# Edge scores in a graph-attention phase: types marked, masked and normalised on GpSimd, three types placed by predicated copies

### What does this kernel compute?

```python
for t in range(T_ITER):                      # T_ITER = 4
    ...                                      # q, k, v from [x_loc, xc, pl * pc]
    edge_score = jnp.zeros(adj.shape, jnp.float32)
    for i in range(n_types):                 # four types are used, i = 1..4
        if types >> i & 1 == 1:
            w1, w2 = (wes[i - 1, :d], wes[i - 1, d:])
            s = (q @ w1)[:, :, None] + (k @ w2)[:, None, :]
            edge_score = edge_score + jnp.where(adj == i, s, 0.0)
    e = jnp.where(edge_score > 0, edge_score, ALPHA * edge_score)   # ALPHA = 0.2
    logits = jnp.where(adj_pos, e, jnp.float32(-9000000000000000.0))
    prob = jax.nn.softmax(logits, axis=-1)
    message = jnp.einsum('bij,bjd->bid', prob, v)
    x_ctx = _lin(jnp.concatenate([xc, message], axis=-1), w_mu, b_mu)
```

### What does the change do?

VectorE no longer takes types 3 and 4 from PSUM and no longer marks types, adds `no_edge` or multiplies by the inverse sum. ScalarE lifts all four types into SBUF. GpSimd masks type 1, adds `no_edge` (prescaled by 1/ALPHA, now ahead of the leaky step), normalises the probabilities, sets the weight columns (which was ScalarE's) and marks the types from a copy of `adj`: for the first turn in the set-up block, for later turns ahead of each turn's scores. VectorE puts the other three types in place with predicated copies: type 4 over type 3 (whose mark is "3 or more"), then type 2 and that result into `edge`. VectorE's order inside a half-round changes with it: the first group `a` of the pair is taken to its maximum, then `ac` of the other pair's first group, then the second group `b`, its type 2 included.

```diff
 # set-up block, new
+            @block.gpsimd
+            def _(pool):
+                pool.wait_ge(big_in, 16 * len(loads2))
+                for s in range(NS):
+                    pool.tensor_copy(adj_now[s][:, :, :], adj[:, s * EB:(s + 1) * EB, :]).then_inc(adj_ok, 1)
+                for s in range(NS):
+                    pool.wait_ge(adj_ok, s + 1)
+                    mark_types(pool, s)
+                pool.wait_ge(types_ok, types(0, NS - 1))
+        def mark_types(pool, s):
+            for m in range(TYPES):
+                pool.tensor_scalar(is_type[s][:, m, :, :], adj_now[s][:, :, :], float(m + 1), None, ALU.is_ge if m == 2 else ALU.is_equal).then_inc(types_ok, 1)
+            pool.tensor_scalar(no_edge[s][:, :, :], adj_now[s][:, :, :], 0.0, NO_EDGE / ALPHA, ALU.is_le, ALU.mult).then_inc(types_ok, 1)
 # ScalarE: order beside the other pair
-                    for s in scores[:1]:
-                        lift(i, t_scores, s)
+                    lift(i, t_scores, scores[0], 0)
                     for s in other:
                         keep_probT(i, t - 1, s)
-                    for s in scores[1:]:
-                        lift(i, t_scores, s)
-                    for s in other:
-                        set_columns(i, t, s)
+                    lift(i, t_scores, scores[0], 1)
+                    for two in range(2):
+                        lift(i, t_scores, scores[1], two)
                     for s, o in zip(scores, other):
+                        keep_v(i, t, o)
                         exp(i, t_scores, s)
-                        keep_v(i, t, o)
 # GpSimd, main block (ON_POOL = 1)
-                        pool.tensor_tensor(scored[s][:, :, 0:2, :], lifted[s][:, :, :, :], is_type[s][:, :, 0:2, :], ALU.mult)
-                        pool.tensor_tensor(half[s][:, :, :, :], scored[s][:, :, 0:2, :], scored[s][:, :, 2:4, :], ALU.add).then_inc(half_ok, 1)
+                def base(i, t, s):
+                    pool.wait_ge(lifted_ok, 2 * round_(i, t, s) - 1)
+                    pool.tensor_tensor(lifted[s][:, 0:ON_POOL, :, :], lifted[s][:, 0:ON_POOL, :, :], is_type[s][:, 0:ON_POOL, :, :], ALU.mult)
+                    one = lifted[s][:, 0, :, :]
+                    pool.tensor_tensor(edge[s][:, :, :], one, no_edge[s][:, :, :], ALU.add).then_inc(base_ok, 1)
+                def to_prob(i, t, s):
+                    pool.wait_ge(inv_ok, round_(i, t, s))
+                    pool.tensor_tensor(prob[s][:, :, :], prob[s][:, :, :],
+                                       inv_sum[s][:, :].unsqueeze(2).to_broadcast([S, EB, S]), ALU.mult).then_inc(prob_ok, 1)
+                def scores(i, t, pair):
+                    for s in pair:
+                        base(i, t, s)
+                    for s in pair:
+                        to_prob(i, t, s)
+                    if t is not LAST:
+                        for s in pair:
+                            pool.wait_ge(c_raw, round_(i, t, s))
+                            pool.sem_inc(columns_due, 1)
+                            set_columns(i, t + 1, s)
+                def next_turn(i):
+                    for s in range(NS):
+                        set_columns(i, 0, s)
+                        pool.tensor_copy(adj_now[s][:, :, :], adj[:, bass.ds((i * NS + s) * EB, EB), :]).then_inc(adj_ok, 1)
+                    for s in range(NS):
+                        pool.wait_ge(adj_ok, turn(i, s))
+                        pool.sem_inc(adj_due, 1)
+                        mark_types(pool, s)
 # VectorE
+                def pick(i, t, s, into, m):
+                    dve.sem_inc(lift_seen, 1)
+                    dve.copy_predicated(into, is_type[s][:, m, :, :].bitcast(i32), lifted[s][:, m, :, :]).then_inc(picked_ok, 1)
                 def beside(i, t_scores, scores, t, other, first=False):
-                    for s in scores:
-                        late_types(i, t_scores, s)
+                    a, b = scores
                     if not first:
-                        update(i, t - 1, other)
+                        message(i, t - 1, other[0])
+                    pick_second(i, t_scores, a)
+                    if not first:
+                        message(i, t - 1, other[1])
+                    pick_last(i, t_scores, a)
+                    if not first:
+                        context(i, t - 1, other)
+                    pick_both(i, t_scores, a)
                     for s in other:
                         multiply(i, t, s)
-                        if first:
-                            mark_types(i, s)
-                    for s in scores:
-                        to_max(i, t_scores, s)
-                    for s, o in zip(scores, other):
-                        keep_ac(i, t, o)
-                        to_prob(i, t_scores, s)
+                    relu(i, t_scores, a)
+                    to_max(i, t_scores, a)
+                    keep_ac(i, t, other[0])
+                    pick_second(i, t_scores, b)
+                    pick_last(i, t_scores, b)
+                    pick_both(i, t_scores, b)
+                    relu(i, t_scores, b)
+                    keep_ac(i, t, other[1])
+                    to_max(i, t_scores, b)
+                    for s in scores:
+                        invert(i, t_scores, s)
```

More of the change, by code:

```diff
@@ L120, in edge_phase @@
         xg, plT, mT, xcT, xctxT, msgT = (per(n, [D, ET]) for n in ("xg", "plT", "mT", "xcT", "xctxT", "msgT"))
-        is_type, scored = per("is_type", [S, EB, TYPES, S]), per("scored", [S, EB, TYPES, S])
-        lifted, half = per("lifted", [S, EB, 2, S]), per("half", [S, EB, 2, S])
-        no_edge, edge, logit, prob, probT = (per(n, [S, EB, S]) for n in ("no_edge", "edge", "logit", "prob", "probT"))
+        is_type, lifted = per("is_type", [S, TYPES, EB, S]), per("lifted", [S, TYPES, EB, S])
+        adj_now, edge, logit, prob, probT = (per(n, [S, EB, S]) for n in ("adj_now", "edge", "logit", "prob", "probT"))
+        no_edge = per("no_edge", [S, EB, S])
         v_tok, ac = per("v_tok", [S, EB, D]), per("ac", [S, EB, 2 * TYPES])
@@ L142, in edge_phase, with types @@
                   (w_cbT[:, :, :], a["w_cbT"].rearrange("(c p) o -> p c o", p=D))]
-        small_in, big_in = sem("small_in"), sem("big_in")
+        ON_POOL, PICKS = 1, 3
+        small_in, big_in, adj_ok, types_ok = (sem(n) for n in ("small_in", "big_in", "adj_ok", "types_ok"))
+        def types(i, s):
+            return i * (NS * (TYPES + 1)) + (s + 1) * (TYPES + 1)
+        def mark_types(pool, s):
+            for m in range(TYPES):
+                pool.tensor_scalar(is_type[s][:, m, :, :], adj_now[s][:, :, :], float(m + 1), None, ALU.is_ge if m == 2 else ALU.is_equal)                    .then_inc(types_ok, 1)
+            pool.tensor_scalar(no_edge[s][:, :, :], adj_now[s][:, :, :], 0.0, NO_EDGE / ALPHA, ALU.is_le, ALU.mult).then_inc(types_ok, 1)
         q_lin_raw, q_lin_ok, q_step, q_ok = (sem(n) for n in ("q_lin_raw", "q_lin_ok", "q_step", "q_ok"))
@@ L251, in _ @@
                 dve.sem_inc(xc_ok, NS)
[L254 to L259, removed]
+        (x_ok, pl_raw, pl_ok, combined_raw, group_done, pc_raw, m_ok, v_raw, v_ok, ac_ok, c_raw, lifted_ok,
+         lift_seen, masked_ok, summed_ok, base_ok, picked_ok, relu_ok, max_ok, exp_ok, inv_ok, prob_ok, probT_raw, probT_ok,
+         msg_raw, msg_ok, mu_raw, xctx_ok, columns_ok, columns_due, adj_due) = signals.take_all(
+            "x_ok pl_raw pl_ok combined_raw group_done pc_raw m_ok v_raw v_ok ac_ok c_raw lifted_ok "
+            "lift_seen masked_ok summed_ok base_ok picked_ok relu_ok max_ok exp_ok inv_ok prob_ok probT_raw probT_ok "
+            "msg_raw msg_ok mu_raw xctx_ok columns_ok columns_due adj_due")
         def turn(i, s):
@@ L267, in xc_count @@
             return i * ((T_ITER + 1) * NS) + t * NS + (NS + s + 1)
-        def types(i, s):
-            return i * (NS * (TYPES + 1)) + (s + 1) * (TYPES + 1)
         def round_(i, t, s):
@@ L345, in _ @@
             def _(act):
-                def set_columns(i, t, s):
-                    act.activation(w_vac[s][:, :, :, D:VAC], edge_w[:, :, bass.ds(t * B + i * (NS * EB) + s * EB, EB), :]
-                                   .rearrange("p c b m -> p b c m"), ACT.Copy).then_inc(columns_ok, 1)
                 def keep_v(i, t, s):
@@ L355, in keep_v, with lift @@
                                    ACT.Copy).then_inc(v_ok, 1)
-                def lift(i, t, s):
+                def lift(i, t, s, two):
                     act.wait_ge(c_raw, round_(i, t, s))
-                    for b in range(EB):
-                        for m in range(2):
-                            ins = act.activation(lifted[s][:, b, m, :], PS[:, X[s], (b * 2 + m) * S:(b * 2 + m + 1) * S],
+                    for m in (2 * two, 2 * two + 1):
+                        for b in range(EB):
+                            ins = act.activation(lifted[s][:, m, b, :], PS[:, (X, Y)[two][s], (b * 2 + m % 2) * S:(b * 2 + m % 2 + 1) * S],
```

(107 more changed lines are left out.)

### Where does the old version spend its time?

How to read it: one execution, slowest core, us unless ns; L and a number is a source line. 1 busy time by engine, 2 the same in 40 slices (tenths; PEclk the granted TensorE clock), 3 DMA queues, 4 the chain that set the end, 5 groups by cost and what they waited for, 6 DMA issues and landing times. The chain is left out here.

```text
span 1719.5 us, 33075 instructions
## 1 busy us (share of the span) xinstructions
PE 1346.9 (78%) x10056; PEld 968.4 (56%) x10056; DVE 1197.7 (70%) x3112; ACT 758.6 (44%) x2595; POOL 638.3 (37%) x873
## 2 busy tenths in 40 slices
PE   4786877877848889999985566559999997884995
PEld 2665656666635566666664344325555555763774
DVE  3787777878746678888872877558888884443554
ACT  1443443433427668777872333323333322341441
POOL 0442433424411112212111455535454532655663
PEclk8998999999979999999997677669999997897998
DMA  5000000000069991000000133531111203112334
GB/s 181 1 0 1 0 0 0 0 0 0 0 141 204 204 207 18 0 0 0 0 0 16 52 109 114 150 96 68 52 71 49 73 25 102 40 38 68 82 88 156
DMA packets 136426, 103.34 MB, mean 60 GB/s; under 512 B 27142, under 2 KB 127498, under 8 KB 134050
## 3 DMA queue, kind: packets, MB, share of 16 engines
q1 hardware_dynamic: 131810, 93.98, 22.4%
q0 software_dynamic: 4544, 8.47, 1.5%
HBM read 43.63 MB, written 59.70 MB: 60 GB/s over the span
## 5 line engine op out<-in xcount | busy, mean ns | idle before, releaser
L428 POOL TENSOR_TENSOR scored<-lifted,is_type 128x512 f32<-128x512 f32 x64 | 81.3, 1271 | 302.5 <-ACT lifted L362 302.4
L939 ACT ACTIVATE weight<-PS,head_nmax 128x128 f32<-128x128 f32 x512 | 145.2, 385 | 17.1 <-DVE head_nmax L1072 17.1
L1811 PE MATMUL PS<-x3T,diag 128*128 128x256 f32 x512 | 143.3, 403 | 3.7 <-DVE x3T L1932 3.6
L1869 ACT ACTIVATE diag<-ident,decay 128x128 f32<-128x128 f32 x256 | 86.4, 393 | 109.1 <-PE PS L1811 84.8
L1925 DVE SCALAR_TENSOR_TENSOR grown<-x3T,decay_now,PS 128x256 f32<-128x256 f32 x256 | 111.6, 477 | 22.4 <-POOL decay_now L1757 7.4
L369 ACT ACTIVATE prob<-logit,neg_max 128x128 f32<-128x128 f32 x128 | 50.0, 392 | 174.5 <-DVE neg_max L482 174.5
L303 PE MATMUL PS<-ident,ac 128*128 128x128 f32 x512 | 72.6, 293 | 58.5 <-ACT v_tok L354 58.5
L1811 PEld LDWEIGHTS PS<-x3T,diag 128*128 128x128 f32 x512 | 90.2, 196 | 21.1 <-issue 4.1
L1932 DVE TENSOR_SCALAR x3T<-PS 128x512 f32<-128x512 f32 x128 | 88.3, 690 | 17.3 <-PE PS L1811 11.2
L1072 DVE TENSOR_REDUCE head_nmax<-PS 128x4 f32<-128x512 f32 x128 | 85.2, 679 | 21.3 <-PE PS L800 21.3
L303 PEld LDWEIGHTS PS<-ident,ac 128*128 128x128 f32 x512 | 60.5, 148 | 68.7 <-DVE ac L458 63.1
(11 more groups left out here) (343 smaller groups left out, 3725.7 us busy)
## 6 DMA issues: line engine op xcount, KB each, us to landing
rows_d<-no_row SPq DMA_DIRECT2D x7, 3640.0 KB, 43.2
x_part<-xn_d SPq DMA_DIRECT2D x16, 1024.0 KB, 4.7
xn_d<-xn_high SPq DMA_DIRECT2D x32, 256.0 KB, 2.7
xn_d<-xn_low SPq DMA_DIRECT2D x32, 256.0 KB, 3.1
xnT<-rows_d SPq DMA_DIRECT2D x78, 65.0 KB, 1.9
gateT<-y_d SPq DMA_DIRECT2D x16, 256.0 KB, 5.7
rows_d<-no_row SPq DMA_DIRECT2D x1, 3705.0 KB, 42.7
xT<-in_xT SPq DMA_DIRECT2D x1, 2048.0 KB, 9.9
```

What stands on the lines that cost most here:

```text
L428: pool.tensor_tensor(scored[s][:, :, 0:2, :], lifted[s][:, :, :, :], is_type[s][:, :, 0:2, :], ALU.mult)\
L939: ins = act.activation(weight[s][:, n, :], PS[:, 4 + 2 * s + r % 2, j * S:(j + 1) * S], ACT.Exp, bias=head_nmax[s][:, n:n + 1])
L1811: mm = pe.matmul(PS[:, bank(j, g), (g % 2) * DI:(g % 2 + 1) * DI], diag[:, j % DIAGS, g, :], state[(j - 1) % RING][:, g, :], start=False, ...
L1869: ins = act.activation(diag[:, j % DIAGS, g, :], ident[:, :], ACT.Copy, scale=decay[:, g, bass.ds(c * STEPS + j, 1)])
```

### What were the times without the change?

| | before |
|---|---|
| median of three runs | 1721.33 us |
| profiled execution, its own time | 1721.26 us |
| its span in the profile | 1719.5 us |
| TensorE busy (matmul) | 1346.9 us, 78% |
| VectorE busy | 1197.7 us, 70% |
| ScalarE busy | 758.6 us, 44% |
| GpSimd busy | 638.3 us, 37% |
| granted TensorE clock, mean | 0.903 |

### What happened to the run time?

New time over old: 1.0114, so slower.

The kernel became slower: 1739.85 us after (median of five runs, 1734.03 to 1743.51) against 1721.67 us before (median of five), a ratio of 1.0114 with a 95% interval of 1.0092 to 1.0135. That is 18.2 us more, where 18 us less had been forecast.

What follows compares the result with a forecast made beforehand. It took no engine as full in the edge phase, where a loop through VectorE closes every 11.6 us. Gains of 8 and 20 us less 10 us of set-up gave 18 us less, 1703 us, between 1684 and 1728.

Steps and rivals of the forecast that it cites:

- The turn's start: Start of each turn: without VectorE's type marks the first scores end about 5 us sooner, 20 us over four turns.
- Later turns, where the marks should just hide: Later turns' starts: GpSimd's marks hide behind the last tail, barely, so no cost was put in the sum.
- The steady half-rounds: Edge phase: the 11.6 us loop falls to about 11.3 us, 0.3 us gained over some 28 half-rounds, 8 us.
- the transposes would move up: Steady half-rounds: first group's ac no longer waits for the second group's logits, so TensorE's transposes start about 1.4 us earlier.
- Moving the normalising to GpSimd, which I had charged: Steady half-rounds: the second group's normalising product takes 0.68 us on GpSimd instead of 0.42 on VectorE.
- The set-up: Before the first block can end, GpSimd does 4 copies and 20 marks: 9 to 13 us lost once, 10 taken.
- The way to the other side that I had named: GpSimd marks of about 1 us: start costs 20 us, later turns wait some 7, 1725 us or more; slower overall 0.21.

### Why was the prediction wrong?

The forecast was 1703 us, from 8 us of gain in the steady half-rounds, 20 us at the starts of the turns, and 10 us of loss at the set-up; the kernel took 1739.85 us, 18.2 us more than before instead of 18 us less.

The main cause of the slowdown is the type marking on GpSimd, above all its first 20 marks, which stand in the set-up block that all engines must end. They ran until 49.5 us, so the main block started at 50.18 us instead of 35.22. With only those 20 moved to VectorE's end of the set-up block the kernel took 1726.62 us, no longer distinguishable from before (ratio 1.0014, 0.9995 to 1.0032); with all marks back on VectorE and everything else of the change kept it took 1715.39 us, faster than before (0.9931, 0.9903 to 0.9959). Of these 8.9 us the edge phase of its profiled execution shows 3.0; where the rest comes from is open.

The distance from the forecast has another order. Of some 36 us, the starts of the turns make about 16, the steady half-rounds 12, the set-up 5 and the ends of the turns 3.

- **The turn's start, 20 us in the sum: the step that failed most.** I saw VectorE's marks take 3.71 us before the change and counted about 5 us a turn as won once they were gone. Measured over four turns, the first two half-rounds became 3.1 us shorter, 3.8 us with the stretch ahead of the very first `ac`. Two things took the rest. The marks that now run on GpSimd held up the first masks (next point). And the wait for marks was replaced by another: VectorE, in order, now lists the first pair's copies ahead of the other pair's mT, and those copies wait for GpSimd's mask and add. Even with all marks on VectorE, so that GpSimd was free, the gain was 10.6 us and not 20; VectorE still idled 3.76 us there in the third turn, and TensorE came out of its own pause of 3.97 us at a granted clock of 0.50 (1.2 GHz), so that its v products took 5.8 us instead of 3.0. The forecast had no term for either; no run separates the two.
- **Later turns, where the marks should just hide: they did not.** In the third turn GpSimd ended them 3.1 us after ScalarE had started to lift the scores, and VectorE idled 5.51 us; with all marks on VectorE GpSimd could mask 1.2 us after that start. Marks on GpSimd cost these three turns 6.9 us together (115.4, 113.3 and 115.3 us against 112.2, 112.4 and 112.5 with all marks on VectorE), all of it in the starts of the turns.
- **The steady half-rounds, 8 us in the sum: wrong sign, 3.7 us lost over 20 of them** (the forecast counted 28, with the eight at the starts of turns). That the transposes would move up came true; that the loop shortens to about 11.3 us did not, it went from 11.61 to 11.80 us. The step that failed here is the list of what lies on the loop: the forecast names the second group's three copies behind `ac`, but not the first group's copy that VectorE does between xcT and mT, and it prices every copy at 0.42 us; this one takes 0.83 us where GpSimd's add runs beside it. With that one copy moved behind mT the half-round took 11.40 us. Moving the normalising to GpSimd, which I had charged, was not the limit: with it back on VectorE the half-rounds kept 11.8 us.
- **The set-up, 10 us in the sum: right mechanism, wrong size, 15.0 us measured,** and 16.8 us if ScalarE's wait is taken, since the loads landed 1.8 us sooner in the profiled execution after the change. I priced a mark at 0.5 to 0.68 us, from a GpSimd product of the same shape at 0.68 us; for the lower end I had no row. A mark took 0.855 us, and with its second operation (`no_edge`) 1.08 us. VectorE does four marks in 0.89 us and a `no_edge` in 0.28 us.
- **What the sum had no term for: the ends of the turns, 3.4 us lost.** There the pair's scores run with little beside them. No experiment took this piece apart, and none of the four got back more than 1.1 us of it.

The way to the other side that I had named, marks of about 1 us that cost 20 us at the start and some 7 us in each later turn, is the one that came true, with smaller costs (15 to 17 us, and 2.3 us a later turn). The time still came out above the 1725 us that I gave for it, since the gains set against those costs did not come.

On elementwise work on GpSimd the Trainium skill could have warned me: its page GPSIMD Engine Reference, section 3.1 "Elementwise — side-by-side cycle accounting", gives 1 cycle an element for VectorE and about 2.6 for GpSimd, a figure that it ties to an operation with two inputs, and keeps "use DVE for elementwise" as the rule. The trace agrees in direction and goes further for the marks, which have one input: four took 3.46 us on GpSimd and 0.89 us on VectorE for 128x256 elements each, a factor of 3.9.

### What carries over to other kernels?

Work moved to an idle engine is paid in full where a barrier follows it, a point that all engines must reach, as the 20 marks here: look for the end of the block, not for the engine's busy share, and price the operation by the same operation on that engine, not by one of the same shape. Where an engine takes its work in order, a new instruction that waits for another engine delays all that is listed behind it, so instructions of the other chain that feed the longest loop (here mT) go ahead of it. A change in several parts can hold a gain and a loss: here the marking alone turned a ratio of 0.9931 into one of 1.0114. The two remedies found, marks on VectorE and the joining copy behind mT, were not run together.

### What did the runs show of the hardware?

A predicated copy of 128x256 took 0.44 to 0.46 us alone, and 0.66 to 0.98 us where a GpSimd product or add of SBUF data was already running at its start; in the kernel after, all 36 such copies ended 0.30 to 0.31 us after the GpSimd operation did. Where the GpSimd operation started during the copy (29 times), the copy kept its 0.43 to 0.45 us, and the GpSimd product was stretched, from 0.72 to at most 0.92 us. The two VectorE operations mT and the message, which read PSUM and SBUF, kept 0.47 to 0.49 us throughout. The Trainium skill, page "SBUF — State Buffer", section "Who interferes with whom", says that a VectorE instruction with two SBUF inputs contends with a GpSimd instruction that reads SBUF, and that the port pair they share is an exclusive lock, so that who comes first decides who blocks; the trace agrees: the copy that started at 318.54 ended 0.3 us after GpSimd's add of 318.35 to 319.07, not 0.45 us after its own start.

The marks on VectorE show the same in the kernel before. Alone, four took 0.89 us. Four that started at 273.89 us together with GpSimd's add took 0.89 us as well, and the add 2.21 us, where it mostly took 1.27; the four from 275.29 us, which met that add and the next two GpSimd operations, took 3.71 us. So most of the 3.71 us on which the forecast for the turns' starts rested was waiting for GpSimd: with the marks back on VectorE at a moment when GpSimd was idle, the same four took 0.88 us.
